# A two-hop graph layer and an attention layer on one core: later closings of hop 1, two sets of PSUM banks, another order at both ends

## The edit

All closings of hop 1 but the first eight go to slots 106 to 129 (before: 72 to 115). Products 7, 8, 10 and 11 take the eight banks in turn too, 9, 12 and 13 keep to five of them by a table, with waits where layer 1's use of a bank meets them. At the start the load of Theta goes behind the third tile of x, and ScalarE and VectorE take the layer norm's steps ahead of the first splits. In the second half ScalarE stages projections and copies transposes ahead of deviations. The maximum of the first batch is turned by TensorE, reduced by VectorE and spread by a matmul; its clip, factors and scale come earlier by 4 to 5 slots; two of the first four weight tiles are made before the last product ends, two after. TensorE opens each bank of the first batch when that bank's addition is done, not when all are.

```diff
@@ -77,11 +77,13 @@
...
 RAW_RING = 6
+CLOSE_LATE = 98
 HOMES = (dict(Z11=2, Z21=1, Z12=5, Z22=4, R12=0, R11=3, R22=2, R21=1),
...
 JOBS = 2 * NT
+FEW = {9: (4, 0, 1, 2, 3, 0, 1, 2), 12: (4, 0, 1, 2, 3, 4, 0, 1), 13: (2, 3, 4, 0, 1, 2, 3, 4)}
@@ -110,6 +112,8 @@
...
     group, m = divmod(i, TILES)
+    if TILES <= i < JOBS:
+        return CLOSE_LATE + i
     return done_slot(7 * (group // 4) + CLOSING[group % 4], m) + m % MT
@@ -149,9 +153,9 @@
...
         return m % MT
-    if n < 7:
-        return (bank_turn(n, m) + MT) % 8
-    return bank_turn(n, m) % 5
+    if n in FEW:
+        return FEW[n][m]
+    return (bank_turn(n, m) + MT) % 8
@@ -219,6 +223,8 @@
...
         rden = sb("rden", [P, NT])
+        top = sb("top", [2, 1])
+        top_diag = sb("top_diag", [2, 2])
         ps = ctx.enter_context(nc.psum_tensor("ps", [P, 8, 512], F32))
@@ -229,6 +235,7 @@
...
         pad = t_cat[0:DMA, 0, :]
+        ones = t_cat[0:2, 1, :]
@@ -290,6 +297,9 @@
...
         all_max = sem("all_max")
+        own_turned = sem("own_turned")
+        top_ready = sem("top_ready")
+        top_spread = sem("top_spread")
         passed = sem("passed")
@@ -477,7 +487,7 @@
...
                 load_x(j)
-                if j == 0:
+                if j == 2:
                     sp.dma_start(th[:, :, :], theta.rearrange("(m f) o -> f m o", f=D)).then_inc(theta_in, DMA)
@@ -505,7 +515,7 @@
...
                 for t in range(NT):
-                    if c == (202, 208, 217, 225)[t // NW] + t % NW:
+                    if c == (202, 208, 222, 228)[t // NW] + t % NW:
                         load_mt(t)
@@ -642,9 +652,7 @@
...
                     store_ds(0)
-                if s == 212:
-                    reduce_max(0, 0)
-                if s == 230:
+                if s == 228:
                     reduce_max(1, 1)
@@ -774,7 +782,7 @@
...
             for s in range(-7, LAST + NT):
-                if 0 <= s + 3 < LAST:
+                if 0 <= s < LAST - 3:
                     high(s + 3)
@@ -790,33 +798,35 @@
...
                         high_part(0, k)
+                for v in range(JOBS):
+                    if c_slot(v) == s - 7:
+                        stage_g(v)
+                for v in range(JOBS):
+                    if c_slot(v) == s - 6:
+                        copy_ht(JOBS + v, c_bank(v))
                 for j in range(JOBS):
...
                         deviation(j)
-                for v in range(JOBS):
-                    if c_slot(v) == s - 6:
-                        copy_ht(JOBS + v, c_bank(v))
-                for v in range(JOBS):
-                    if c_slot(v) == s - 3:
-                        deviation(JOBS + v)
+                if s < 0 <= s + 3:
+                    high(s + 3)
                 for n in range(1, PRODUCTS):
...
                 for v in range(JOBS):
-                    if c_slot(v) == s - 7:
-                        stage_g(v)
+                    if c_slot(v) == s - 3:
+                        deviation(JOBS + v)
                 for v in range(JOBS):
...
                     stage_ds(0, PS_TC)
-                if s == 220:
+                if s == 215:
                     factor(0, 0)
-                if s == 235:
+                if s == 234:
                     factor(0, 1)
@@ -959,6 +969,18 @@
...
+            def top_of_all():
+
+                dve.wait_ge(own_turned, 1)
+                nc.vector.reduce_max(top[:, :], ps[0:2, PS_TC, 0:P], AX.X).then_inc(top_ready, 1)
+                dve.wait_ge(top_ready, 2)
+                nc.vector.tensor_scalar(top_diag[:, :], ident[0:2, 0:2], top[:, 0:1], None, ALU.mult).then_inc(top_ready, 1)
+
+            def keep_top():
+
+                dve.wait_ge(top_spread, 1)
+                nc.vector.tensor_copy(dm[:, 0, 2:4], ps[:, PS_TC, 0:2]).then_inc(all_max, 1)
+
             def clip(i, e):
@@ -1069,7 +1091,7 @@
...
                         stats_a(j)
-                if s == -4:
+                if s == -3:
                     dve.wait_ge(theta_in, 2 * DMA)
@@ -1077,38 +1099,48 @@
...
                     nc.vector.tensor_scalar(t_cat[:, 0, :], t_cat[:, 0, :], 2.0, None, ALU.mult).then_inc(set_up, 1)
+                if s < 0 <= s + 3:
+                    low(s + 3)
                 if s == 30:
...
                     nc.vector.tensor_copy(w_ext[:, D:D + 2], ps[:, PS_Z2, 0:2]).then_inc(set_up, 1)
+                if s == 200:
+                    dve.wait_ge(projected, JOBS)
+                    nc.vector.memset(ones, 1.0).then_inc(top_ready, 1)
                 if s == 212:
                     own(0, 0)
-                if s == 219:
+                if s == 213:
+                    top_of_all()
+                if s == 215:
+                    keep_top()
                     clip(0, 0)
-                if s == 222:
+                if s == 218:
                     scale(0, 0)
-                if 222 <= s < 222 + NW:
-                    u = s - 222
+                if s in (219, 221):
+                    u = s // 2 - 109
                     dve.wait_ge(chunk_used, LAST - TILES + 2 * u + 2)
                     weights(0, 0, 0, range(u, u + 1))
-                elif 222 + NW <= s < 222 + NT:
-                    jj, u = divmod(s - 222, NW)
+                if s == LAST:
+                    dve.wait_ge(chunk_used, LAST)
+                if LAST <= s < LAST + NT - 2:
+                    jj, u = divmod(s - LAST + 2, NW)
                     weights(0, 0, jj, range(u, u + 1))
-                if s == 229:
+                if s == 228:
                     own(0, 1)
+                if s == 233:
+                    clip(0, 1)
                 if s == 235:
-                    clip(0, 1)
-                if s == 237:
                     scale(0, 1)
-                if s >= 222 + NT:
-                    u = s - 222 - NT
+                if s >= LAST + NT - 2:
+                    u = s - (LAST + NT - 2)
                     weights(0, 1, 0, range(u, u + 1))
...
                         residual(v)
-            weights(0, 1, 0, range(NW - 2, NW - 1))
+            weights(0, 1, 0, range(2, NW - 1))
             finish(0, 0, False)
@@ -1127,6 +1159,10 @@
...
                 pe.wait_ge(h_ready, j + 1)
+                if j == JOBS:
+                    pe.wait_ge(added, added_count(8, MT - 1))
+                if j == JOBS + TILES:
+                    pe.wait_ge(added, added_count(11, MT - 1))
                 if j > 0:
@@ -1173,6 +1209,10 @@
...
                 before = acc_before(n, m)
+                if n == 10 and m == 1:
+                    pe.wait_ge(ht_ready, JOBS + TILES)
+                elif n == 10 and m == 2:
+                    pe.wait_ge(g_staged, TILES)
                 if before is None:
@@ -1207,12 +1247,14 @@
...
-            def group(b, e, jj, first=False, final=False, slots=range(NW)):
+            def group(b, e, jj, first=False, final=False, slots=range(NW), fresh=False):
                 for u in slots:
...
                         opens = first and u == 0 and t % PER == 0
+                        if opens and fresh and t // PER < NB - 1:
+                            pe.wait_ge(added, added_count(PRODUCTS - 1, MT - 1 + t // PER))
                         if opens:
@@ -1232,12 +1274,11 @@
...
                     if s == LAST:
-                        pe.wait_ge(added, added_count(PRODUCTS - 1, TILES - 1))
                         pe.wait_ge(g_scaled, 1)
...
                     jj, u = divmod(s - LAST, NW)
-                    group(0, 0, jj, first=jj == 0, final=jj == NG - 1, slots=range(u, u + 1))
+                    group(0, 0, jj, first=jj == 0, final=jj == NG - 1, slots=range(u, u + 1), fresh=s == LAST)
                 for j in range(JOBS):
@@ -1249,6 +1290,10 @@
...
                     pe.wait_ge(ds_staged, 1)
+                if s == 213:
+                    pe.wait_ge(top_ready, 2)
+                if s == 215:
+                    pe.wait_ge(all_max, 1)
                 for v in range(JOBS):
@@ -1262,6 +1307,15 @@
...
                     turn_ds(0, PS_TC)
+                if s == 212:
+                    pe.wait_ge(own_max, 2)
+                    pe.wait_ge(ht_ready, JOBS + 20)
+                    nc.tensor.transpose(ps[0:2, PS_TC, 0:P], dm[:, 0, 0:2], ident[:, :]).then_inc(own_turned, 1)
+                if s == 214:
+                    pe.wait_ge(top_ready, 3)
+                    pe.wait_ge(ht_ready, JOBS + 21)
+                    nc.tensor.matmul(ps[:, PS_TC, 0:2], ones, top_diag[:, :],
+                                     start=True, stop=True).then_inc(top_spread, 1)
```

## What the kernel has to compute

```python
# x: (8, 2048, 128), adj: (2048, 2048), all f32
# layer 0: two Chebyshev hops over the same adj, five features, one projection
h  = maximum(layernorm(x), 0)
x1 = einsum('bnf,nw->bwf', h, adj)
x2 = 2 * einsum('bnf,nw->bwf', x1, adj) - h
x  = x + relu(concat([h, x1, x2, x1, x2]) @ Theta1 + bias)
# layer 1: attention with the mask adj > 0
h  = maximum(layernorm(x), 0) @ w
e  = leaky_relu((h @ a_src)[:, :, None] + (h @ a_dst)[:, None, :], 0.2)
x  = x + softmax(where(adj > 0, e, -inf)) @ h
```

## Where the time went without the edit

| what | value |
|---|---|
| time, median of 3 | 1264.01 us |
| profiled execution, its own time | 1266.09 us |
| its span | 1264.4 us |
| TensorE (PE) busy | 1226.7 us, 97% |
| VectorE (DVE) / ScalarE (ACT) / GpSimd (POOL) busy | 917.0 / 465.1 / 383.4 us |
| TensorE waits before its first transposes | 11.5 us |
| TensorE waits for split chunks (a_lo of DVE), all | 5.0 us, 5 times, longest 3.0 us |
| TensorE idle in 0:20 / 360:400 / 760:800 us | 13.7 / 5.0 / 6.1 us |
| TensorE's last window, 1255:1264.4 us, idle | 7.7 us |

### Profiler output for the unedited kernel

How to read it: one execution, slowest core, us unless ns; L and a number is a source line. 1 busy time by engine, 2 the same in 40 slices (tenths; PEclk the granted TensorE clock), 3 DMA queues, 4 the chain that set the end, 5 groups by cost and what they waited for, 6 DMA issues and landing times. The chain is left out here.

```text
span 1264.4 us, 21882 instructions
## 1 busy us (share of the span) xinstructions
PE 1226.7 (97%) x8069; PEld 1107.2 (88%) x8069; DVE 917.0 (73%) x1502; ACT 465.1 (37%) x1031; POOL 383.4 (30%) x380
## 2 busy tenths in 40 slices
PE   5999999999998999999999998999999999999997
PEld 4898998888876888887788886999999999999997
DVE  5655567976879735966688968967787787777773
ACT  5778663323322343662346765330101010101101
POOL 4444456565777501325124334310000000000000
PEclk9999999999999999999999998999999999999999
DMA  8999898979999634749767889234041221404011
GB/s 210 249 227 221 226 286 283 309 254 197 278 296 316 233 97 132 230 161 269 181 203 277 302 303 313 78 95 135 1 134 47 87 100 33 133 0 133 0 34 34
DMA packets 216772, 224.28 MB, mean 177 GB/s; under 512 B 79792, under 2 KB 148304, under 8 KB 215664
## 3 DMA queue, kind: packets, MB, share of 16 engines
q1 hardware_dynamic: 204416, 182.04, 50.6%
q0 software_dynamic: 12272, 41.18, 9.2%
HBM read 147.39 MB, written 67.39 MB: 170 GB/s over the span
## 5 line engine op out<-in xcount | busy, mean ns | idle before, releaser
L1220 PE MATMUL ps<-g,wt 128*128 128x129 f32 (+1 forms) x4096 | 466.3, 277 | 3.1 <-DVE blocks L902 3.0
L1220 PEld LDWEIGHTS ps<-g,wt 128*128 128x128 f32 x4096 | 463.5, 193 | 4.8 <-DVE blocks L902 3.3
L1203 PE MATMUL ps<-parts,a_hi 128*128 128x512 f32 x896 | 358.4, 400 | 8.0 <-DVE a_lo L853 5.0
L1205 PE MATMUL ps<-parts,a_lo 128*128 128x512 f32 x896 | 349.7, 390 | 0.0
L1204 PE MATMUL ps<-parts,a_hi 128*128 128x512 f32 x896 | 348.8, 389 | 0.0
L853 DVE TENSOR_TENSOR a_lo<-a_raw,a_hi 128x512 fp32r<-128x512 f32 x224 | 198.2, 887 | 130.8 <-ACT a_hi L670 129.9
L670 ACT ACTIVATE a_hi<-a_raw 128x512 fp32r<-128x512 f32 x224 | 141.1, 630 | 298.1 <-PE ps L1205 263.2
L1203 PEld LDWEIGHTS ps<-parts,a_hi 128*128 128x128 f32 x896 | 168.4, 188 | 46.5 <-DVE a_lo L853 7.5
L1205 PEld LDWEIGHTS ps<-parts,a_lo 128*128 128x128 f32 x896 | 168.1, 188 | 36.2
L1204 PEld LDWEIGHTS ps<-parts,a_hi 128*128 128x128 f32 x896 | 168.6, 188 | 31.9
L990 DVE SCALAR_TENSOR_TENSOR wt<-a_raw,rq,mt 128x2048 f32<-128x2048 f32 x64 | 149.3, 2349 | 42.7 <-PE ps L1220 42.7
(11 more groups left out here) (85 smaller groups left out, 780.9 us busy)
## 6 DMA issues: line engine op xcount, KB each, us to landing
a_raw<-in_adj SPq DMA_DIRECT2D x160, 256.0 KB, 4.1
xt<-in_x SPq DMA_DIRECT2D x64, 256.0 KB, 4.2
z_scratch<-z_st POOLq DMA_DIRECT2D x64, 256.0 KB, 3.5
zin<-z_scratch SPq DMA_DIRECT2D x64, 256.0 KB, 4.1
sum_scratch<-a_raw SPq DMA_DIRECT2D x64, 256.0 KB, 4.3
a_raw<-sum_scratch SPq DMA_DIRECT2D x64, 256.0 KB, 4.0
xt<-in_adj SPq DMA_DIRECT2D x48, 256.0 KB, 5.0
g<-g_scratch SPq DMA_DIRECT2D x8, 1040.0 KB, 8.0
```

The source lines that it names most:

```text
L1203: nc.tensor.matmul(acc(n, m), a_hi[:, q, mm, :], hi, start=k == 0, stop=False)
L1205: last = nc.tensor.matmul(acc(n, m), a_lo[:, q, mm, :], hi, start=False, stop=k == TILES - 1)
L1220: last = nc.tensor.matmul(ps[:, t // PER, col:col + GC], wt[:, u, P * t:P * (t + 1)], g[e][:, jj * NW + u, 0:GC], start=opens, stop=True, ...
```

## Forecast, written ahead of the run

The prediction took TensorE to bound the kernel, nearly all the rest hiding behind it. Its terms summed as 1264 - 5 - 2 - 7 - 1 + 2 = 1251 us, 8 times in 10 between 1245 and 1261.

## Measured

Run time went down by 1.7%.

The changed kernel takes 1244.39 us (median of 4, 1244.12 to 1244.67) against 1265.8 us for the kernel before in the same rounds: ratio 0.9831, 95% interval 0.9803 to 0.9859.

A forecast was written before the change was run, and what follows sets the result against it.

The forecast's parts named there:

- the waits for banks: Hop 2: TensorE waits 1.2 and 1.1 us for banks; about 2 us expected back.
- the passage from the last product to the first batch: TensorE waits 2.8 us for staging, 3.0 for additions, plus slow first records; 7 of 8.3 us expected back.
- the maximum on TensorE: Slots 212 to 215: TensorE stands in order behind the maximum's steps on VectorE; about 2 us lost.
- slow clock: First 32 records of the first batch take 6.2 us where later ones take 3.7, the clock having fallen: 2.5 more.
- product 6: 360 to 400 us: 30 matmuls missing, 6.7 us lost, read as VectorE's contention with GpSimd; 5 us expected back.
- The start: Start of the kernel: the first tile of x comes sooner, about 1 us of the 11.5 gained.
- The way to the other side: TensorE stands at slot 212, clock falls, 24 closings hold VectorE up in products 7 and 8: about 1272 us.

## Review

### Why the prediction was right in direction and too small in size

The kernel came out 21.4 us faster (1265.8 to 1244.39 us) where 13 us were forecast, just below the range of 1245 to 1261. Three steps of the forecast failed: the waits for banks were taken as 2 us and were worth 5.2; the passage from the last product to the first batch was taken as 7 us gained by new orders, and was worth 9.1, which the new orders alone do not give; and 2 us were set down as lost to the maximum on TensorE, where 0.7 were.

The main cause of the 21.4 us is in three parts, each shown by a run that undid it. First, the earlier place of the first batch's clip, factors and scale, together with new orders around it, ends TensorE's two waits ahead of the attention batches and its slow clock behind them: 9.4 us slower without them. Second, the later closings of hop 1 end a shortage in product 6: 5.3 us slower with the closings back. Third, eight banks in turn end the waits where products 7, 8, 10 and 11 open banks: with the old turn in products 7 to 12 the kernel took 9.7 us more, 6.7 of them at those places and the rest at the opening of product 13, where neither the kernel before nor the changed one waits; by the traces of before and after it is 5.2 us.

- **Product 6: the place right, the size a little low, the cause open.** The forecast counted 30 missing matmuls, 6.7 us, and expected 5 back; all 6.7 came back by the traces of before and after, and 5.3 us were lost with the closings alone put back. It put the loss down to VectorE being slowed by GpSimd. The slowing is real: a split with two operands in SBUF takes 0.68 us by itself and up to 1.78 us beside GpSimd's tensor_tensor, and additions that read PSUM stay at 0.67 us. The Trainium skill, page "SBUF — State Buffer", section "SBUF: two separate sides", says that VectorE with two SBUF inputs and a GpSimd instruction that reads SBUF lock each other out for a whole instruction; the trace agrees, with 0.68 against 1.78 us, and with memsets in 16 of the old places of the closings the splits kept a mean of 0.93 us. That run cost nothing (1244.58 us), so GpSimd's time alone is not the cause. Nor did pairs of tensor_tensor in the same 16 places, as long as a closing but without its transfer, cost anything (1244.28 us). But they brought only a small part of the slowing back: between 340 and 395 us a split took 1.06 us on the mean, against 1.44 with the closings put back and 0.94 in the changed kernel. So the forecast's cause is neither shown nor ruled out. What the traces show besides is that the sums came late: ScalarE, which makes the first half of a split, waited 31.0 us for GpSimd's sums with the closings put back, and 3.8 us with the pairs. A closing also has a 256 KB load, and SyncE's queue stood 11.5 us in 55 us for it. That this load, by its traffic or its place in the queue, makes the sums late is argued, not shown.
- **Banks: the mis-sized term, 2 us forecast, 5.2 us found.** The forecast added TensorE's idle time, 1.2 + 1.1 us. A matmul of 512 columns is recorded with 0.39 us where one starts every 0.227 us (48 of them in 10.9 us), so each gap is shown about 0.16 us too short and small gaps not at all. Between 420 and 460 us before, the windows show 1.3 us of idle time, but 172 matmuls where 180 fit, which is 1.8 us. The start times of the chunks give the whole of it.
- **Passage: 7 us forecast, 9.1 us found, the mechanism mostly wrong.** The forecast named two orders, ScalarE's staging behind a deviation and a weight tile ahead of the last additions, plus the bank by bank opening, and expected 7 of 8.3 us. All of these undone together cost 0.8 us (1245.24 us), and the two weight tiles alone 0.0 us. With the orders new but clip, factors and scale late, 6.6 us were lost (1251.03 us), and with both undone 9.4 us (1253.77 us), so the orders are worth 2.7 us where the factors stand late. In the kernel before, ScalarE spent 766.5 to 771.9 us on two table loads (1.28 us each) and four exponentials; the deviation that VectorE needed stood behind them and VectorE stood 4.87 us; then the scale and two weight tiles pushed the last additions to 781.1 us, when TensorE had already ended the last product (at 777.2 us; the rows stand below this list). The waits that the forecast read, 2.8 and 3.0 us, were the end of that chain and not its cause. The run with clip, factors and scale late moved ScalarE's factors and VectorE's scale (2.29 us) together; how much each is worth no run shows. The records of the passage also hide part of the loss, as with the banks: 6.1 us of idle time against 6.7 us by start times. The slow clock was read rightly: 2.4 us, from 6.2 to 3.74 us for the first 32 records.
- **The maximum on TensorE: 2 us forecast as a loss, 0.7 us found.** TensorE shows no wait for the maximum's steps. In slots 212 to 216 the changed kernel takes 0.7 us more than the one before (14.3 against 13.6 us), and 0.7 us more than with GpSimd's reduction in its place. But with GpSimd's reduction at the same early slots, the whole kernel took 2.4 us more (1246.78 us), so here the steps on TensorE are the cheaper way.
- **The start: 1 us forecast for the earlier first tile of x, 0.9 us found in one pair of traces, not shown.** Ten kernels with the new start reach slot 36 between 215.4 and 217.6 us, the kernel before at 216.8 us.
- **The way to the other side**, that TensorE stands at slot 212 for data of the batch that has not landed, and that the 24 closings in a row hold VectorE up in products 7 and 8 (about 1272 us), did not come: the data was there (its first maximum was taken at 723.6 us, in slot 212, which began at 722.4 us), and products 7 and 8 ran at 89 or 90 matmuls in 20 us with the moved closings.

The chain of the passage in the kernel before, from the timeline (ScalarE's two table loads with the last exponential between them, VectorE's wait, the scale, two weight tiles, the additions):

```profile
766.46 1.28 ACT L760 ACT_TABLE_LOAD   x1
...
768.55 1.99 ACT L768 ACTIVATE s_b<-s_b,dm 128x2048 f32<-128x2048 f32 x1
770.56 1.28 ACT L682 ACT_TABLE_LOAD   x1
...
772.18 0.18 DVE L927 RECIPROCAL rstd<-sd 128x4 f32<-128x4 f32 x1 [4.87 <-ACT sd L682]
...
772.48 2.29 DVE L978 TENSOR_TENSOR g<-g,rq 128x2048 f32<-128x2048 f32 x1
...
774.68 2.35 DVE L990 SCALAR_TENSOR_TENSOR wt<-s_b,rq,mt 128x2048 f32<-128x2048 f32 x1
...
778.87 2.32 DVE L990 SCALAR_TENSOR_TENSOR wt<-s_b,rq,mt 128x2048 f32<-128x2048 f32 x1
...
781.10 2.48 DVE L902 TENSOR_TENSOR blocks<-ps,blocks 128x512 f32<-128x512 f32 x4
```

The sum of the shares as forecast was 13 us, and the shares as found are 1 + 6.7 + 5.2 + 9.1 = 22 us; the 0.7 us of the maximum is nearly made up by 0.5 us that slots 208 to 210 gained. Of the 9 us between forecast and finding, 3.2 are the banks', 2.1 the passage's, 1.7 product 6's and 2 the loss that was set against the gains.

### What to carry to other kernels

When a busy engine waits, follow the wait back by at least two engines before you name its cause: the additions were late because VectorE had stood for ScalarE, which was loading tables for work that could have been done five slots sooner. Size TensorE's loss by the start times of equal instructions, or by their number in a window, and not by its idle time. And an experiment that puts in a stand-in for one resource of a moved operation (its queue time, its port, its transfers) is cheap: here memsets took away the explanation by GpSimd's queue time. Read in its trace whether the stand-in brings back the effect that it stands for: the pairs of tensor_tensor did so only in part, and an unchanged time then decides nothing on it.

### What the runs showed of the hardware that was not expected

- GpSimd's PARTITION_ALL_REDUCE is recorded with 0.37 us, yet 11.4 us passed from its operands to its start, and GpSimd shows no record for 14.2 us ahead of it. In the kernel before it was 9.0 us from the end of the operands' last reduction (737.3 us) to its start (746.3 us). The way by TensorE and VectorE took 10.1 us from the first maximum to the spread one, most of it laid into slots in which other work went on.
- Full occupation of VectorE is by itself no sign of loss at TensorE: 19.81 us of 20 with 90 matmuls kept in the kernel with the pairs of tensor_tensor, 20.00 of 20 with 86 in the one with the closings put back.
- TensorE's granted clock after the standstills at the passage was 0.50 in 784 to 788 us before the change, and 32 records took 6.2 us in place of 3.74; with waits of 0.35 us there it stayed at 1.00.
